# A phase of four in one kernel: the FP4 feed-forward net from a counted loop to a written-out pipeline with its steps in other orders and on other engines

### What is the reference?

```python
def fp4_quant_dequant(x):                      # blocks of 16 along the last dimension
    xb = x.reshape(shape[:-1] + (shape[-1] // BLOCK, BLOCK))
    scale = jnp.max(jnp.abs(xb), axis=-1, keepdims=True) / 6.0
    scale = jnp.maximum(scale, jnp.float32(1e-12))
    xn = xb / scale
    idx = jnp.searchsorted(_MID, jnp.abs(xn))
    q = _GRID[idx] * jnp.sign(xn) * scale      # grid 0, 0.5, 1, 1.5, 2, 3, 4, 6
    return q.reshape(shape)

def fp4_linear(x, w):
    return jnp.einsum('bsk,nk->bsn', fp4_quant_dequant(x), fp4_quant_dequant(w))

gate = fp4_linear(x, w_gate)                   # 128 -> 352
y = fp4_linear(x, w_up)                        # 128 -> 352
h = jax.nn.silu(gate) * y
return fp4_linear(h, w_down)                   # 352 -> 128

x = x + _L0_ffn_ref(_layernorm(x, axis=-1), L0_ffn_w_gate, L0_ffn_w_up, L0_ffn_w_down)
```

### What does the change do?

The loop is gone: `pipeline` writes out the phase. Each engine now has an order of its own, in which each step carries a lag of 0, 1 or 2 sequences, so that three sequences are in work at once; the steps of the four tiles are placed one by one, each result has a semaphore of its own, and the PSUM banks are assigned anew (`B_BANK`). ScalarE adds the constant to the step in a second activation, so that VectorE's sum is a plain `tensor_tensor` of two operands. The subtraction for the hidden values, and the centring and scaling of the layer norm (two operations on 128x512 in place of four on 128x128), are on GpSimd. The subtraction for the input stays on VectorE. The reduction, the reciprocals, the masks, the matmuls and the transposes are the same in size and number. `summed` and `rounded` write a plane `HW[:, t, 4]` and `scaled` a plane `HW[:, t, 5]`.

```diff
-B_AHEAD = ("stats", "normalise", "quotient", "x_exponent", "x_round", "turn_in", "first_gate")
-B_ORDER = [("stats",), ("gate", 2), ("normalise",), ("quotient",), ("gate", 3), ("x_exponent",), ("exponent", 0),
-           ("exponent", 1), ("x_round",), ("exponent", 2), ("exponent", 3), ("round", 0), ("round", 1),
-           ("turn_in",), ("turn_h", 0), ("round", 2), ("round", 3), ("first_gate", 0), ("turn_h", 1),
-           ("first_gate", 1), ("down", 0), ("turn_h", 2), ("down", 1), ("turn_h", 3), ("down", 2), ("down", 3),
-           ("add",)]
...
-def b_turns(eng, steps):
-    take(B_ORDER, B_AHEAD, steps, None, (0,))
-    with eng.Fori(0, B - 1) as i:
-        take(B_ORDER, B_AHEAD, steps, (i,), (i + 1,))
-    take(B_ORDER, B_AHEAD, steps, (B - 1,), None)
+B_TENSOR_ORDER = [(1, "gate", 0), (2, "turn_h", 3), (2, "turn_h", 2), (2, "turn_h", 1), (2, "turn_h", 0),
+                  (2, "down"), (0, "turn_in"), (0, "gate", 2), (0, "gate", 3), (0, "gate", 1)]
+B_VECTOR_ORDER = [(0, "stats"), (2, "summed", 3), (2, "exponent", 0), (2, "summed", 2), (1, "silu", 2),
+                  (1, "silu", 3), (1, "hidden", 2), (1, "hidden", 3), (1, "maxima", 2), (1, "silu", 1),
+                  (0, "x_maxima"), (1, "hidden", 1), (0, "x_reciprocal"), (1, "maxima", 3), (1, "maxima", 1),
+                  (1, "silu", 0), (2, "summed", 0), (0, "x_exponent"), (1, "hidden", 0), (1, "reciprocal", 1),
+                  (1, "reciprocal", 2), (1, "reciprocal", 3), (0, "x_rounded"), (1, "exponent", 1),
+                  (1, "maxima", 0), (1, "exponent", 3), (1, "exponent", 2), (1, "reciprocal", 0), (1, "summed", 1),
+                  (2, "add")]
+B_SCALAR_ORDER = [(2, "step", 0), (1, "gate", 1), (1, "gate", 0), (0, "x_step"), (2, "turn_h", 3),
+                  (2, "turn_h", 1), (2, "turn_h", 2), (2, "turn_h", 0), (1, "step", 1), (0, "turn_in"),
+                  (1, "step", 3), (1, "step", 2), (0, "gate", 2), (0, "gate", 3)]
+B_POOL_ORDER = [(0, "deviation"), (0, "normalise"), (2, "rounded", 3), (2, "rounded", 2), (2, "scaled", 2),
+                (0, "x_scales"), (0, "x_quotient"), (2, "scaled", 3), (2, "rounded", 0), (1, "scales", 2),
+                (2, "scaled", 0), (1, "quotient", 1), (1, "quotient", 2), (1, "quotient", 3), (1, "scales", 3),
+                (0, "x_scaled"), (1, "quotient", 0), (1, "rounded", 1), (1, "scales", 1), (1, "scales", 0),
+                (1, "scaled", 1)]
+B_BANK = {("gate", 0): 2, ("turn_h", 3): 3, ("turn_h", 2): 4, ("turn_h", 1): 0, ("turn_h", 0): 7, ("down",): 6,
+        ("turn_in",): 1, ("gate", 2): 4, ("gate", 3): 2, ("gate", 1): 6}
...
-            def normalise(i):
-                v.wait_ge(ln.ready.sem, ln.ready.at(i))
-                v.wait_ge(x_n.sem, x_n.prior(i))
                 for t in range(TL):
-                    v.tensor_scalar(V[:, t * P:(t + 1) * P], tile2(X, i * TL + t), ln.mean(t), ln.scale(t),
-                                    ALU.subtract, ALU.mult).then_inc(v_ready.sem, 1)
-                v.wait_ge(v_ready.sem, v_ready.at(i, TL - 1))
-                v.wait_ge(x_scale.sem, x_scale.prior(i))
-                v.tensor_reduce(XS[:, 0, :], blocks(V[:]), AX.X, ALU.max, apply_absolute_value=True)\
-                    .then_inc(x_max.sem, 1)
+                    v.bn_stats(BN[:, t, :], X[:, i * TL + t, :]).then_inc(bn.sem, 1)
...
+            def x_maxima(i):
+                v.wait_ge(v_ready.sem, v_ready.at(i))
+                v.tensor_reduce(XS[:, 0, :], blocks(V[:].rearrange("p t d -> p (t d)")), AX.X, ALU.max,
+                                apply_absolute_value=True).then_inc(x_max.sem, 1)
...
-                v.wait_ge(x_r.sem, x_r.at(i))
-                v.scalar_tensor_tensor(XW[:, 3, :], XW[:, 2, :], MAGIC, XW[:, 0, :], ALU.add,
-                                       ALU.add).then_inc(x_round.sem, 1)
-                v.wait_ge(x_round.sem, x_round.at(i, 0))
-                v.wait_ge(x_q.sem, x_q.prior(i))
-                v.scalar_tensor_tensor(XW[:, 4, :], XW[:, 2, :], MAGIC, XW[:, 3, :], ALU.add, ALU.subtract,
-                                       reverse1=True).then_inc(x_round.sem, 1)
-
-            def gate(i, t):
-                gb, ub = banks[:, 2 * (t % 2), 0:FF0], banks[:, 2 * (t % 2) + 1, 0:FF0]
-                v.wait_ge(g_th.sem, g_th.at(i, t))
-                v.scalar_tensor_tensor(GU[:, t, :], TH[:, t, :], 1.0, gb, ALU.add, ALU.mult).then_inc(g_silu.sem, 1)
-                v.wait_ge(g_silu.sem, g_silu.at(i, t))
-                v.wait_ge(h_n.sem, h_n.prior(i, t))
-                v.scalar_tensor_tensor(HH[:, t, :], GU[:, t, :], 0.5, ub, ALU.mult, ALU.mult).then_inc(h_ready.sem, 1)
-                v.wait_ge(h_ready.sem, h_ready.at(i, t))
-                v.wait_ge(h_scale.sem, h_scale.prior(i, t))
+                v.wait_ge(x_big.sem, x_big.at(i))
+                v.tensor_tensor(XW[:, 4, :], XW[:, 3, :], XW[:, 0, :], ALU.add).then_inc(x_sum.sem, 1)
+                v.wait_ge(x_sum.sem, x_sum.at(i))
+                v.tensor_tensor(XW[:, 5, :], XW[:, 4, :], XW[:, 3, :], ALU.subtract).then_inc(x_round.sem, 1)
...
+            def silu(i, t):
+                v.wait_ge(g_th[t].sem, g_th[t].at(i))
+                v.scalar_tensor_tensor(GU[:, t, :], TH[:, t, :], 1.0, banks[:, B_BANK["gate", t], 0:FF0], ALU.add,
+                                       ALU.mult).then_inc(g_silu[t].sem, 1)
...
+            def hidden(i, t):
+                v.wait_ge(g_silu[t].sem, g_silu[t].at(i))
+                v.scalar_tensor_tensor(HH[:, t, :], GU[:, t, :], 0.5, banks[:, B_BANK["gate", t] + 1, 0:FF0], ALU.mult,
+                                       ALU.mult).then_inc(h_ready[t].sem, 1)
...
             def exponent(i, t):
-                v.wait_ge(h_n.sem, h_n.at(i, t))
+                if t == 0:
...
                 v.tensor_scalar(HW[:, t, 1, :].bitcast(U32), HW[:, t, 0, :].bitcast(U32), EXPONENT, None,
-                                ALU.bitwise_and).then_inc(h_e.sem, 1)
-
-            def rounded(i, t):
-                v.wait_ge(h_r.sem, h_r.at(i, t))
-                v.scalar_tensor_tensor(HW[:, t, 3, :], HW[:, t, 2, :], MAGIC, HW[:, t, 0, :], ALU.add,
-                                       ALU.add).then_inc(h_round.sem, 1)
-                v.wait_ge(h_round.sem, h_round.at(i, 2 * t))
-                v.scalar_tensor_tensor(HW[:, t, 3, :], HW[:, t, 2, :], MAGIC, HW[:, t, 3, :], ALU.add,
-                                       ALU.subtract, reverse1=True).then_inc(h_round.sem, 1)
+                                ALU.bitwise_and).then_inc(h_e[t].sem, 1)
+
+            def summed(i, t):
+                if t == 0:
+                    if i >= B - 3:
+                        v.wait_ge(h_big[0].sem, h_big[0].at(i))
+                elif t == 1:
+                    v.wait_ge(h_big[1].sem, h_big[1].at(i))
+                elif t == 2:
+                    v.wait_ge(h_big[2].sem, h_big[2].at(i))
+                elif t == 3:
+                    v.wait_ge(h_big[3].sem, h_big[3].at(i))
+                v.tensor_tensor(HW[:, t, 4, :], HW[:, t, 3, :], HW[:, t, 0, :], ALU.add).then_inc(h_sum[t].sem, 1)
...
+                v.wait_ge(y_ps.sem, y_ps.at(i))
+                v.tensor_tensor(sequence(i), banks[:, B_BANK["down",], :].rearrange("p (t d) -> p t d", t=TL), sequence(i),
                                 ALU.add).then_inc(x_out.sem, 1)
...
+            def normalise(i):
+                p.wait_ge(rr_ready.sem, rr_ready.at(i))
+                p.tensor_tensor(V[:], sequence(i), bc(AG[:, :, 0], D), ALU.subtract).then_inc(centred.sem, 1)
+                p.wait_ge(centred.sem, centred.at(i))
+                p.wait_ge(rr_ready.sem, rr_ready.at(i))
+                p.tensor_tensor(V[:], V[:], bc(RR[:, 1, :], D), ALU.mult).then_inc(v_ready.sem, 1)
...
+            def x_quotient(i):
+                p.wait_ge(x_rec.sem, x_rec.at(i))
+                p.tensor_tensor(blocks(XW[:, 0, :]), blocks(V[:].rearrange("p t d -> p (t d)")), bc(XS[:, 1, :], BLK),
+                                ALU.mult).then_inc(x_n.sem, 1)
...
+                p.wait_ge(x_round.sem, x_round.at(i))
+                p.tensor_tensor(blocks(XW[:, 6, :]), blocks(XW[:, 5, :]), bc(XS[:, 2, :], BLK), ALU.mult)\
                     .then_inc(x_q.sem, 1)
...
+            def rounded(i, t):
+                p.wait_ge(h_sum[t].sem, h_sum[t].at(i))
+                p.tensor_tensor(HW[:, t, 4, :], HW[:, t, 4, :], HW[:, t, 3, :], ALU.subtract).then_inc(h_round[t].sem, 1)
...
+                if t == 0:
+                    p.wait_ge(h_round[0].sem, h_round[0].at(i))
...
+                p.tensor_tensor(blocks(HW[:, t, 5, :]), blocks(HW[:, t, 4, :]), bc(HS[:, t, 3, :], BLK),
+                                ALU.mult).then_inc(h_q[t].sem, 1)
+
+            pipeline(B_POOL_ORDER, dict(deviation=deviation, normalise=normalise, x_scales=x_scales,
+                                        x_quotient=x_quotient, x_scaled=x_scaled, scales=scales, quotient=quotient,
```

(127 more changed lines are left out.)

102 lines of the change are left out of this document (44 added, 58 removed).

### What does the profiler show before the change?

One profiled execution on the slowest core, in us unless ns is written; L12 is line 12 of the kernel. 1 busy time (PEld: TensorE's weight loads), 2 busy tenths in 40 slices (PEclk: granted clock), 3 DMA queues, 4 the chain that ended last, 5 costly groups with the idle time before them and its releaser, 6 DMA issues. The chain is left out here.

```text
span 1769.7 us, 40724 instructions
## 1 busy us (share of the span) xinstructions
PE 1382.8 (78%) x15493; PEld 936.7 (53%) x15545; DVE 1208.5 (68%) x3052; ACT 886.6 (50%) x1607; POOL 1034.8 (58%) x1046
## 2 busy tenths in 40 slices
PE   2787887255541588888889848999999999999997
PEld 1566566133331245555455426666666666666664
DVE  2988886788874566666667345777777777777753
ACT  3665663223320155455455525566666666666652
POOL 4888784244444233444443367777777777777760
PEclk9898999577775699899999969999999999999999
DMA  3000000000000011111010010000000000000000
GB/s 102 1 1 1 1 1 1 0 0 0 0 1 22 27 34 32 40 38 32 26 32 28 2 79 5 5 5 5 6 5 5 5 5 5 11 11 11 11 11 22
DMA packets 34792, 27.85 MB, mean 16 GB/s; under 512 B 15026, under 2 KB 32627, under 8 KB 34611
## 3 DMA queue, kind: packets, MB, share of 16 engines
q1 hardware_dynamic: 34610, 25.34, 4.6%
HBM read 8.02 MB, written 2.10 MB: 6 GB/s over the span
## 5 line engine op out<-in xcount | busy, mean ns | idle before, releaser
L1103 DVE TENSOR_REDUCE c_mx<-banks 128x1 f32<-128x512 f32 (+3 forms) x512 | 214.1, 482 | 148.4 <-PE banks L1395 148.2
L1192 ACT ACTIVATE c_pt<-banks 128x512 f32<-128x512 f32 (+1 forms) x384 | 173.0, 529 | 148.8 <-PE banks L1421 114.4
L1797 POOL TENSOR_TENSOR d_ss<-d_ss,mhalf 128x16 f32<-128x16 f32 x64 | 187.7, 2932 | 5.3
L1298 POOL TENSOR_SCALAR_AFFINE_SELECT c_pt<-c_pt 128x384 f32<-128x384 f32 x128 | 67.0, 523 | 193.1 <-ACT c_pt L1192 192.5
L1802 POOL TENSOR_TENSOR d_qa<-d_qa,d_qb 128x1024 f32<-128x1024 f32 x64 | 150.6, 2363 | 0.0
L1393 PE MATMUL banks<-c_ks,c_qs 128*128 128x128 bf16 (+3 forms) x488 | 120.8, 319 | 25.7 <-DVE c_mx L1103 10.0
L1989 PE MATMUL banks<-d_wq,d_ht 128*128 128x512 f32 x256 | 126.8, 620 | 16.3 <-DVE d_qb L1678 10.0
L1395 PE MATMUL banks<-masks_sb 128*128 128x128 bf16 x512 | 99.3, 232 | 38.4 <-DMA c_ks<-in_ones 29.2
L431 POOL TENSOR_TENSOR a_yh<-a_yh,a_tp 128x511 f32<-128x511 f32 (+2 forms) x96 | 116.6, 1220 | 19.1 <-ACT a_tp L483 13.9
L1808 POOL TENSOR_TENSOR d_qn<-d_qa,d_ss 128x1024 f32<-128x1024 f32 x64 | 121.8, 1904 | 2.3
L1393 PEld LDWEIGHTS banks<-c_ks,c_qs 128*128 128x128 bf16 x512 | 52.6, 103 | 125.9 <-DVE c_mx L1103 38.4
(11 more groups left out here) (287 smaller groups left out, 4096.0 us busy)
## 6 DMA issues: line engine op xcount, KB each, us to landing
c_qs<-c_part SPq DMA_DIRECT2D x96, 64.0 KB
c_ks<-c_part SPq DMA_DIRECT2D x192, 32.0 KB
out<-x SPq DMA_DIRECT2D x8, 256.0 KB, 2.6
d_hs<-y SPq DMA_DIRECT2D x64, 31.8 KB
d_w<-in_d_w SPq DMA_DIRECT2D x2, 857.0 KB, 8.1
d_wq<-in_d_wq SPq DMA_DIRECT2D x2, 832.0 KB, 6.1
c_qs<-c_mhl SPq DMA_DIRECT2D x64, 4.0 KB
d_hs<-y SPq DMA_DIRECT2D x48, 0.2 KB
```

The source lines that it names most:

```text
L1103: last = v.tensor_reduce(MX[:, h // QUAD, h % 2, h % QUAD // 2, t:t + 1], banks[:, b, at:at + (t + 1) * P], AX.X, ALU.max)
L1192: a.activation(PT[h % (2 * QUAD)][:, at:at + n], banks[:, 3 + b, 0:n], ACT.Exp)\
L1797: p.tensor_tensor(SS[:, 2, t, :], SS[:, 1, t, :], g["mhalf"][:, 0:2 * H2], ALU.pow)\
```

### What were the times without the change?

| what | value |
|---|---|
| median of 3 runs | 1775.49 us (1774.13 to 1777.73) |
| the profiled execution | 1771.86 us, its span 1769.7 us |
| DVE, POOL, ACT, PE busy over the span | 1208.5, 1034.8, 886.6, 1382.8 us |
| first instruction of the phase on DVE (weights, L759) | starts at 310.96 us |
| first statistics of the loop's data (L95) | start at 320.15 us |
| stretch 410.5 to 433.5 us, about one turn of the loop | DVE busy 20.58 of 23.00 us, PE 10.87, POOL 10.73, ACT 6.75, granted clock 0.70 |
| stretch 433.5 to 456.5 us | DVE busy 20.72 of 23.00 us, PE 10.87, POOL 11.49, ACT 6.74, granted clock 0.70 |
| DVE's longest wait between 410.4 and 502.5 us | 2.0 us in all (L813 on ACT, 3 times) |

### Did it help?

Faster: a run takes 1.1% less time than it did.

The changed kernel takes 1753.07 us (median of 4 runs, 1751.35 to 1760.0), the kernel before 1774.81 us (median of 4, 1770.38 to 1777.73). The ratio is 0.9887, 95% interval 0.9853 to 0.9921: 21.7 us less between the medians. The forecast was 1741 us, 1729 to 1757: right in direction, with a gain of 34 us where 22 came.

A forecast was written before the change was run, and what follows sets the result against it. VectorE was taken to bound the phase; filling about 16 us, seven slots at 19.3 us and draining 13 + 7 us make 171 us against 205.5, about 34 us saved: 1741 us, between 1729 and 1757 us.

The forecast's parts named there:

- The phase is bounded by VectorE: In the loop phase, VectorE is the limit, busy 20.6 to 20.7 us of each 23.0 us turn.
- Turns follow each other at 23.0 us: In the old loop, turn length taken as (525.0 - 363.8) / 7 = 23.0 us, with short handshakes between.
- The terms of the moved work: Per turn, VectorE loses subtractions 3.5 us, layer norm 1.55, sums 0.8, together 5.9; GpSimd rises to 16.8 us.
- ScalarE's second activation fits into its idle time: In each turn, ScalarE, busy 6.8 us before, takes the added activation within its idle time.
- A turn of 19.3 us: In the new phase, 17.2 us of VectorE work plus waits and stretch beside GpSimd gives 19.3 us a turn.
- Fills in 16 us, drains in 20 us: At the phase's ends, the pipeline fills in about 16 us and drains in 13 + 7 us.
- The other phases keep their time: Outside the changed phase, code stays the same and time was assumed unchanged.

### Why the direction was right and the size and the reason were wrong

**The main cause.** The gain comes from the new schedule (an order of steps for each engine, with three sequences in work), and not from the moved operations. With the new orders and every operation in its old place the kernel took 1753.9 us, against 1753.1 us for the whole change and 1774.8 us for the kernel before, and the phase (from the first statistics to the end of the last add) took 188.7 us in both, against 205.5 us. That same kernel has a semaphore for each result, newly assigned PSUM banks and added planes; what each of these is worth beside the orders wasn't measured. Writing the old loop out without a new order gave 1776.8 us, ratio 1.0000 (0.9984 to 1.0016): the loop itself cost nothing that shows. The forecast put the new order at nothing and the whole gain on the moves, so as far as its reasons go the direction came right by luck. So did the time's place in the forecast range, as far as the two profiled executions tell: the phase saved 16.8 us of the 34 that were forecast, and 1774.8 less 16.8 is 1758 us, above the upper bound of 1757; the rest of the gain between the medians lies outside the phase.

**What the order does.** Under the old order VectorE was busy for 21.61 us of a turn of 24.0 us, under the new one with the same operations for 20.04 us of 20.45 us. Its idle time fell by 2.0 us: its waits for the tanh and for the down projection, 0.68 and 0.4 to 0.75 us in the full turns, are gone in the full slots behind the second, and there are fewer gaps behind operations that read the result just written. Its busy time fell by 1.6 us, and one part of that is the four subtractions, which take 0.64 us each for 0.88; the input's two rounding operations went the other way, to 1.02 and 1.16 us from 0.68 and 0.69. A part of the fall in both can be read from start to start: 0.55 us for two 352-column operations of which the second needs the first, 0.44 us for two that don't. When six such pairs were put back the phase grew by 3.4 us, but in slots with a fast down projection the slot grew by 0.15 us only; how the 3.5 us a slot divide between neighbours, waits and three sequences at once stays open.

**Why the moved operations bring nothing.** The forecast took 5.9 us a turn off VectorE. Between the two kernels with the new orders, without and with the moves, its busy time fell from 20.04 to 18.35 us, and the slot (the distance from one sequence to the next) went from 20.45 to 20.50 us. Behind VectorE two other limits stand at almost the same length.
- One is GpSimd's queue. With the move it holds 18.4 us of work and its gaps. When TensorE was kept at full clock, VectorE's wait at the add was gone and it waited 1.6 us for GpSimd's normalisation instead; the slot was 20.5 us.
- The other is TensorE at its lower clock level in a ring: VectorE's hidden tile 0, transposes, ScalarE's copies, down projection, add, and VectorE's work up to the next hidden tile 0. The projection takes 5.1 us there and 2.9 us at the full clock. With GpSimd's subtractions cut to 16 of 352 columns VectorE waited up to 2.3 us at that add; the slot was 20.2 to 21.0 us. Cutting the projection to 8 of its 24 matmuls took this wait away and made one of 2.4 us for the tanh, slot 20.7 us, so it decides nothing here.
- With both taken away at once (the subtractions on 16 columns and idle matmuls in TensorE's gap), the slot was 18.1 us and the kernel took 1739.2 us, ratio 0.9798 (0.9766 to 0.9830).

So the moves do relieve VectorE, and would pay if GpSimd and TensorE had room: 20.45 to 18.1 us is a bound for it, since that last kernel left most of the subtraction out. With the idle matmuls and every operation in its old place the slot stayed at 20.47 us.

**The prediction, point by point.**
- "The phase is bounded by VectorE": right, for the kernel before and for the new orders with the old places (20.04 of 20.45 us).
- "Turns follow each other at 23.0 us": wrong. The seven intervals hold one of 17.1 us in which only one sequence is left; the six full ones are 24.0 us. VectorE has 21.6 us of work in such a turn and is idle for 2.4. The forecast took its 5.9 us off the 23.0 and called the remaining 17.2 us VectorE's work, though 2.3 of the 23.0 us were idle by its own numbers; it put them down to handshakes and kept them, and a better order can win them.
- The terms of the moved work: this is the step that failed. 5.9 us were to leave VectorE, with about 2 us of stretch and waits put back. From the kernel before to the changed one its work fell by 3.3 us a turn, of which the order alone took 1.6; the moves took off 1.7 us. The four subtractions and the normalisation, priced at 3.5 and 1.55 us under the old order, cost 2.6 and 1.1 us under the new one with the old places. Against that kernel the moves made the hidden masks longer by 0.18 us each (0.69 for 0.51) and the input's mask by 0.58 us (1.00 for 0.42), which the forecast didn't list one by one, and the two-operand sum takes 0.69 us for 0.65, where 0.52 was assumed (its price was read from an operation with one PSUM operand, which does not stretch). GpSimd's work came to 18.4 us and not 16.8, for its quotients and subtractions take 1.04 and 0.97 us where 0.80 was assumed.
- "ScalarE's second activation fits into its idle time": right, it is busy for 9.7 of 20.5 us.
- "A turn of 19.3 us": it is 20.5 us, and the second of the seven 23.0 us. The seven took 147 us for 135.
- "Fills in 16 us, drains in 20 us": 10.8 and 31.2 us (17.6 and 13.6 us for the last two slots, in the second of which VectorE waits 9.7 us at the add). The sum was 171 us and is 188.7 us; of the 17.6 us between them about 12 are the slots and 11 the drain, less 5 at the filling.
- "The other phases keep their time": to 2.4 us in all between the two profiled executions, 4.5 us less ahead of the phase and 2.2 us more behind it. The code ahead of it is the same in both.

**Contention.** VectorE's subtraction for the input, between SBUF tiles, takes one of two lengths in the changed kernel, 0.69 us in the first slot, where GpSimd is idle, and 1.16 us later beside it (L813: 691/1156/1158 ns), while operations with a PSUM operand take 0.51 us throughout (L822: 507/514/520). The Trainium skill, page "GPSIMD Engine Reference", section "1. Specifications", says that the two engines share their SBUF interfaces and contend where the VectorE instruction has two SBUF inputs or runs in a two-port mode; by that, the trace agrees for the rounding operations, which have two SBUF inputs. In which mode the masks ran no run here shows; they stretched too.

**TensorE's clock.** The granted clock was 0.75 of full speed over a slot of the changed kernel, in which TensorE stands idle for 4.7 us ahead of the transposes and then runs them and the projection slowly (2.82 and 5.14 us); with idle matmuls in that gap it was 1.00, and they took 1.7 and 2.94 us. The Trainium skill, page "TensorE: Matmul & The Clock Gate", section "HAM oscillation — how this bites in real kernels", says that idle gaps between bursts of matmuls put the array back to its lower clock; the trace agrees: the gate matmuls ahead of the gap ran at a granted clock of 1.00, the transposes behind it at 0.50. The length of the gap alone doesn't tell how soon the clock comes back: with the new orders and the old places the gap was 5.66 us, the transposes ran at 0.50 too, and the projection behind them ran at 1.00 in 2.94 us, where the changed kernel has 4.67 us, 0.50, and 0.55 in 5.14 us. What decides between them stays open.

### What carries over to other kernels?

Find the length of a turn from intervals with the same work in them, not from the first and last of a series, and look at what the next-fullest engine would do at the new length before work is moved onto it. When a large relief of the bounding engine moves nothing, take away the other limits together: here the removal of each alone showed next to nothing in the slot, and of both together 12% of it. Here an interleaved order that leaves VectorE almost nothing to wait for took 3.5 us off each turn, and the work taken off VectorE nothing.

### What did the runs show of the hardware beyond that?

Shortening TensorE's work made it slower: with 8 projection matmuls for 24 the twelve gate matmuls behind them took 6.53 us for 3.82, at a granted clock of 0.58 for 1.00. In a kernel with the new orders, the old places and six dependent pairs put back into VectorE's order, the same code ran its projection in 2.94, 5.49, 4.94 and 2.94 us in four slots one after another, and the slots were 20.6, 22.2, 21.7 and 20.6 us long. An operation of one size and shape on VectorE can take three times as long beside GpSimd (a mask of 352 columns in the changed kernel: 330 ns with GpSimd idle, 1162 ns with GpSimd's 128x512 multiplication beside it for 0.96 us). Not every operation of GpSimd does that: a mask that ran wholly beside its power on 128x4 took 335 ns. So a duration read in one order is not the duration in another.
